# A gated residual layer: f32 gate products throughout, and fewer products for the row coefficients

**Profiler page.** One profiled execution on the slowest core, in us unless ns is written; L12 is line 12 of the kernel. 1 busy time (PEld: TensorE's weight loads), 2 busy tenths in 40 slices (PEclk: granted clock), 3 DMA queues, 4 the chain that ended last, 5 costly groups with the idle time before them and its releaser, 6 DMA issues.

```text
span 68.6 us, 1448 instructions
## 1 busy us (share of the span) xinstructions
PE 59.0 (86%) x399; PEld 51.4 (75%) x399; DVE 48.8 (71%) x199; ACT 49.6 (72%) x176; POOL 42.5 (62%) x88
## 2 busy tenths in 40 slices
PE   4998999999407999999999999999999999967800
PEld 4977689999207999889889888988888877855700
DVE  0065469969993058978988996997899798479510
ACT  0735927999931579999899899899989936931230
POOL 6500000599899505997999699799799965056000
PEclk9999999999996589999999999999999999999999
DMA  0999689799989810019939975992500700702634
GB/s 0 252 292 359 206 335 413 241 323 404 363 232 370 332 72 0 0 74 349 356 139 303 320 287 222 304 392 86 241 0 5 306 0 5 296 14 87 224 125 180
DMA packets 5072, 14.59 MB, mean 213 GB/s; under 512 B 692, under 2 KB 1224, under 8 KB 5064
## 3 DMA queue, kind: packets, MB, share of 16 engines
q1 hardware_dynamic: 4744, 14.20, 57.2%
q10 hardware_dynamic: 320, 0.30, 1.3%
HBM read 10.30 MB, written 4.20 MB: 211 GB/s over the span
## 4 chain that ended last, share of the span: by engine, by line
POOL 43%; PE 14%; ACT 13%; issue 12%; DMA 8%; SPq 2%; DVE 2%; POOLq 1%; DVEq 0%; ACTq 0%
POOL xg L351 18%; POOL rs L367 11%; DMA wg_a<-in_wga 8%; POOL pt L379 5%; PE bank L847 5%; ACT junk_a L470 4%; ACT bank L464 3%; POOL lhs L387 3%; PE bank L873 3%; ACT xT L422 2%; POOL tm L357 2%; POOL tq L358 2%; PE bank L785 2%; PE bank L896 2%; POOL qt L380 1%
## 5 line engine op out<-in xcount | busy, mean ns | idle before, releaser
L351 POOL TENSOR_TENSOR xg<-x_sb,xg_gain 128x512 f32<-128x512 f32 x16 | 20.5, 1301 | 10.0 <-DVE xg_gain L629 10.0
L847 PE MATMUL bank<-wg_x,xT 128*128 128x260 f32 (+2 forms) x72 | 21.7, 392 | 0.0
L616 DVE CUSTOM_DVE_ANT_0 junk_v<-bank,wg_sb 128x256 f32<-128x256 f32 x32 | 13.4, 419 | 6.0 <-ACT bank L464 5.9
L470 ACT ACTIVATE junk_a<-bank,stat 128x256 f32<-128x256 f32 x32 | 15.1, 477 | 3.0 <-PE bank L873 3.0
L873 PE MATMUL bank<-consts_sb,xT 128*128 128x128 f32 x64 | 10.8, 295 | 3.6 <-issue 3.2
L847 PE MATMUL bank<-wg_hi,xT_hi 128*128 128x260 f32 (+2 forms) x28 | 13.6, 484 | 0.0
L649 DVE SCALAR_TENSOR_TENSOR xg<-xg,pt,bank 128x256 f32<-128x256 f32 x30 | 12.9, 475 | 0.6 <-PE bank L889 0.6
L464 ACT ACTIVATE bank<-bank 128x256 f32<-128x256 f32 x32 | 12.5, 390 | 0.0
L847 PEld LDWEIGHTS bank<-wg_x,xT 128*128 128x128 f32 x72 | 11.7, 197 | 0.6 <-DVE z L616 0.3
L873 PEld LDWEIGHTS bank<-consts_sb,xT 128*128 128x128 f32 x64 | 7.5, 148 | 5.8 <-issue 4.4
L422 ACT ACTIVATE xT<-xt_sb,gain 128x512 f32<-128x512 f32 x16 | 11.3, 711 | 0.1
(11 more groups left out here) (103 smaller groups left out, 95.9 us busy)
## 6 DMA issues: line engine op xcount, KB each, us to landing
xt_sb<-in_xt SPq DMA_DIRECT2D x8, 512.0 KB, 5.5
x_sb<-in_x SPq DMA_DIRECT2D x8, 512.0 KB, 6.2
out<-xg SPq DMA_DIRECT2D x6, 512.0 KB, 3.3
out<-xg SPq DMA_DIRECT2D x3, 256.0 KB, 2.0
xg_gain<-late_gain_rows SPq DMA_DIRECT2D x1, 512.0 KB, 7.0
wv_sb<-in_wv SPq DMA_DIRECT2D x1, 256.0 KB, 2.9
wo_sb<-in_wo SPq DMA_DIRECT2D x1, 256.0 KB, 3.3
wg_a<-in_wga SPq DMA_DIRECT2D x1, 256.0 KB, 5.2
```

The source lines that it names most:

```text
L351: pool.tensor_tensor(xg[:, b, at], x_sb[:, x_slot(b), at], xg_gain[:, b:b + 1].to_broadcast([P, step_of, D]), ALU.mult).then_inc(xg_ready, 1)
L470: nc.scalar.activation(junk_a[:, u, i], e_pair(b, u, i // 2)[:, (i % 2) * D:(i % 2 + 1) * D], ACT.Square, bias=stat[:, u, i, mean_at(b):me ...
L616: nc.vector.tensor_tensor_reduce(junk_v[:, i], h_bank[h_at(s * TILES + i)][:, W_AT:W_END], wg2_sb[:], 1.0, 0.0, ALU.mult, ALU.add, accum_o ...
L847: mm(h_bank[h_at(s * TILES + i)][:, cols], x1, w, start=(n == 0), stop=False)
```

**Starting point.**

| what | value |
|---|---|
| time, median of 3 runs | 70.63 us (70.63 to 71.06) |
| the profiled execution | 70.44 us, its span 68.6 us |
| busy: TensorE (PE), VectorE (DVE), ScalarE (ACT), GpSimd (POOL) | 59.0, 48.8, 49.6, 42.5 us |
| 28.2 to 33.9 us, one batch of 5.70 us: PE, DVE, ACT, POOL busy | 5.60, 5.13, 5.49, 5.16 us |
| 17.0 to 22.5 us, 5.50 us: PE, DVE, ACT, POOL busy | 2.34, 4.18, 2.92, 5.11 us |
| granted TensorE clock (share of full) at 17.0 to 22.5, 22.5 to 28.2, elsewhere | 0.88, 0.81, 1.00 |
| a gate tile in batch 0 (two f32 products), start 13.49 to the next work at 14.49 | 1.00 us |
| a gate tile in batch 3 (one f32, three f32r products), start 34.21 to 35.13 | 0.92 us |
| VectorE: combines 0 and 1 of a steady batch end, TensorE's first transposes start | 33.60, 33.75 us |
| GpSimd in the chain of waits that ended last | 43% |

**Computes.**

```python
x = x + mask(cond)[:, None, :] * x                  # one gain per batch and column
v = cond @ Wv.T + bv
attn = v @ Wo.T + bo                                # one row per batch
h1 = gelu(concat([x, attn_b]) @ Wg1.T + bg1)        # 512 tokens x 256 per batch
g = sigmoid(h1 @ Wg2.T + bg2)                       # one number per token
fused = g * attn_b + (1 - g) * x
out = x + layernorm(fused) * gamma + beta
```

**Change tried.** Five things, all in one diff. Every gate block is multiplied in f32 from `xT` and `wg_x`, so the high and low parts of x and of the weights and what writes them are gone. VectorE, not ScalarE, scales block 1 of the next batch, between its first logit and its first combines. GpSimd writes the coefficients of a batch, for both row groups, in one product straight into that batch's own columns of `lhs` instead of three products into a slot. The bracket rows are made in bank 1 instead of bank 6, and what waits for them is no longer the transposes of batch 1 but the first turn of the rows. GpSimd scales x in one instruction a batch and one step later (batch s in step s).

```diff
-XG_PIECES = 2
+XG_PIECES = 1
...
-        lhs = sb("lhs", [P, SLOTS + 1, P])
+        lhs = sb("lhs", [P, BATCH * P])
...
-        gain_bank = [e_bank[2], e_bank[3]]
+        gain_bank, bracket_bank = [e_bank[2], e_bank[3]], bank[1][:, 0:D]
...
+        def lhs_cols(b):
+
+            return lhs[:, b * P:(b + 1) * P]
+
+        def lhs_written(b):
+
+            at, apart = b * (P + TILES * PARTS), Q_ROWS - b * TILES * PARTS
+            return lhs[:, at:at + 2 * apart].rearrange("p (w r) -> p w r", w=2)[:, :, 0:TILES * PARTS].rearrange("p w (i c) -> p w i c", i=TILES)
...
             def offsets(b, u):
 
                 pool.wait_ge(tanh_done, b + 1)
+                if b:
+                    pool.wait_ge(lhs_ready, b)
+                    pool.wait_ge(pt_ready, b)
...
             def factors(b, u):
 
                 base = b * POOL_STEPS
-                if b == LAST:
-                    pool.wait_ge(pool_step, base + 2)
-                    pool.tensor_tensor(tq[:, 1], tm[:], stat[:, u, :, mean_at(b)], ALU.mult).then_inc(pool_step, 1)
+                pool.wait_ge(pool_step, base + 2)
+                pool.tensor_tensor(tq[:, 1], tm[:], stat[:, u, :, mean_at(b)], ALU.mult).then_inc(pool_step, 1)
                 pool.wait_ge(ve_ready, b + 1)
                 pool.tensor_tensor(rs[:], ve[:, u], minus_half[:], ALU.pow).then_inc(pool_step, 1)
-                pool.wait_ge(pool_step, base + 3 + (b == LAST))
+                pool.wait_ge(pool_step, base + POOL_STEPS)
+                pool.tensor_tensor(lhs_written(b), tq[:].unsqueeze(3).to_broadcast([P, 2, TILES, PARTS]),
+                                   rs[:].unsqueeze(1).unsqueeze(3).to_broadcast([P, 2, TILES, PARTS]), ALU.mult).then_inc(lhs_ready, 1)
                 if b >= SLOTS:
                     pool.wait_ge(out_ready, (b - SLOTS + 1) * TILES)
...
                 pool.tensor_tensor(pt[:, u], tm[:], rs[:], ALU.mult).then_inc(pt_ready, 1)
-                pool.tensor_tensor(qt[:], tp, rs[:], ALU.mult).then_inc(pool_step, 1)
-                pool.wait_ge(pt_ready, b + 1)
-                pool.tensor_tensor(
-                    lhs_mu[u][:, :, 0:3], pt[:, u].unsqueeze(2).to_broadcast([P, TILES, 3]),
-                    stat[:, u, :, mean_at(b)].unsqueeze(2).to_broadcast([P, TILES, 3]), ALU.mult).then_inc(lhs_ready, 1)
...
-            pool.wait_ge(s_consts, 16)
-            pool.wait_ge(xg_gain_ready, 1)
-            scaled_x(0)
...
-                if has(s, -1):
...
-                    scaled_x(s + 1)
+                if s < BATCH:
...
+                    scaled_x(s)
...
-            act.wait_ge(s_wgx, 16)
-            act.wait_ge(cov_ready, 2)
-            nc.scalar.activation(wg_hi[:], wg_x[:, 0], ACT.Copy).then_inc(wg_hi_ready, 1)
...
-                    high_k0(s + 1, o)
                     tile(1)
                     whole_k0(s + 1, o)
                     tile(2)
-                    whole_k1(s + 1, o)
...
-                def low_part():
+                def whole_k1():
 
                     b = s + 1
-                    dve.wait_ge(xT_hi_ready, b)
-                    nc.vector.scalar_tensor_tensor(xT_lo[:, o], xt_sb[:, x_slot(b), 0], gain[:, 0, b:b + 1], xT_hi[:, o].bitcast(f32),
-                                                   ALU.mult, ALU.subtract).then_inc(xT_lo_ready, 1)
+                    dve.wait_ge(xt_loaded[x_slot(b)], nth_load(b))
+                    if b >= SLOTS:
+                        dve.wait_ge(e_ready, (b - 1) * PAIR)
+                    nc.vector.tensor_scalar(xT[:, o, 1], xt_sb[:, x_slot(b), 1], gain[:, 1, b:b + 1], None, ALU.mult).then_inc(k1_ready, 1)
...
                     if s == 1:
-                        bracket_rows(0)
                         bracket_rows(1)
...
                     logit(0)
                     if first:
-                        low_weights()
                         x_gains(0)
+                    if s < LAST:
+                        whole_k1()
                     if done:
                         combine(0)
                         combine(1)
-                    if s < LAST:
-                        low_part()
+                    if s == 1:
+                        bracket_rows(2)
                     logit(1)
                     if s == 1:
-                        bracket_rows(2)
                         bracket_rows(3)
...
                     logit(2)
+                    if first:
+                        bracket_rows(0)
...
-                pe.wait_ge(xg_gain_ready, 1)
-                mm(e_bank[2][:, 0:D], perm_r[:], row_parts[:], start=True, stop=True).then_inc(ln_rhs_psum, 1)
+                mm(bracket_bank, perm_r[:], row_parts[:], start=True, stop=True).then_inc(ln_rhs_psum, 1)
...
-                    if first:
-                        factors = [(xT[:, u, k, at], wg_x[:, k, cols]) for k in range(KB)]
-                    else:
-                        hi, lo = xT_hi[:, u, at], xT_lo[:, u, at]
-                        factors = [(xT[:, u, 1, at], wg_x[:, 1, cols]), (hi, wg_hi[:, cols]), (hi, wg_lo[:, cols]), (lo, wg_hi[:, cols])]
+                    factors = [(xT[:, u, k, at], wg_x[:, k, cols]) for k in range(KB)]
...
                     elif s == 1:
-                        pe.wait_ge(ln_rhs_ready, TILES)
-                        pe.wait_ge(xg_gain_ready, 2)
+                        pe.wait_ge(xg_gain_ready, j + 1)
...
                 def rows_turn(b):
 
-                    pe.wait_ge(lhs_ready, (b + 1) * 2)
+                    pe.wait_ge(lhs_ready, b + 1)
                     if b >= 1:
                         pe.wait_ge(lhsT_ready, b)
-                    mm(lhs_bank, lhs[:, lhs_slot(b, b % SLOTS)], ident, start=True, stop=True, is_transpose=True).then_inc(lhs_psum, 1)
+                    else:
+                        pe.wait_ge(ln_rhs_ready, TILES)
+                    mm(lhs_bank, lhs_cols(b), ident, start=True, stop=True, is_transpose=True).then_inc(lhs_psum, 1)
```

More of the change, by code:

```diff
@@ L55 @@
 K_IDENT, K_LANE = 0, P
-K_NEGLO, K_ONEHOT = K_LANE + BATCH, K_LANE + BATCH + 1
-K_PERM = K_ONEHOT + BATCH * BATCH
+K_NEGLO = K_LANE + BATCH
+K_PERM = K_NEGLO + 1
 K_TILE = K_PERM + P
@@ L67, in shape_constants @@
     k[:, K_IDENT:K_IDENT + P] = np.eye(P)
-    k[:, K_ONEHOT:K_PERM] = np.eye(BATCH).reshape(1, -1)
     for half in (0, LO):
@@ L112, in build @@
         cond = cols_sb[:, C_COND:C_COND + KB * BATCH].rearrange("p (k b) -> p k b", k=KB)
-        wg_hi = sb("wg_hi", [P, GATE_COLS], f32r)
-        wg_lo = sb("wg_lo", [P, GATE_COLS], f32r)
         ones = sb("ones", [P, P])
@@ L145, in build @@
         xT = sb("xT", [P, SLOTS, KB, TOKENS])
-        xT_hi = sb("xT_hi", [P, SLOTS, TOKENS], f32r)
-        xT_lo = sb("xT_lo", [P, SLOTS, TOKENS], f32r)
         xg = sb("xg", [P, BATCH, TILES, D])
@@ L168, in build @@
         pt = sb("pt", [P, SLOTS, TILES])
-        qt = sb("qt", [P, TILES])
         xp = sb("xp", [P, TILES // 2, D])
-        lhs = sb("lhs", [P, SLOTS + 1, P])
+        lhs = sb("lhs", [P, BATCH * P])
         lhs_hi = sb("lhs_hi", [P, P], f32r)
         lhsT = sb("lhsT", [P, P], f32r)
-        lhs_mu = [lhs[:, u, Q_ROWS:MU_ROWS].rearrange("p (i c) -> p i c", i=TILES) for u in range(SLOTS + 1)]
         bank = [ctx.enter_context(nc.psum_tensor(f"bank{n}", [P, TOKENS], f32)) for n in range(8)]
@@ L193, in h_last @@
             return max((m for m in range(n) if h_at(m) == h_at(n)), default=-1)
-        def lhs_slot(b, u):
-            return SLOTS if b == BATCH - 1 else u
+        def lhs_cols(b):
[3 more added lines that the diff above has]
+            return lhs[:, at:at + 2 * apart].rearrange("p (w r) -> p w r", w=2)[:, :, 0:TILES * PARTS].rearrange("p w (i c) -> p w i c", i=TILES)
         s_cols, s_consts, s_bg1, s_wg2 = sem("s_cols"), sem("s_consts"), sem("s_bg1"), sem("s_wg2")
@@ L204, in build @@
         stored = sem("stored")
-        cleared = sem("cleared")
+        cleared, lhs_cleared = sem("cleared"), sem("lhs_cleared")
         table_loaded = sem("table_loaded")
@@ L213, in build @@
         a_sum_ready, a_sq_ready, ss_a_psum, ss_a_ready = sem("a_sum_ready"), sem("a_sq_ready"), sem("ss_a_psum"), sem("ss_a_ready")
-        cov_ready, wg_hi_ready, wg_lo_ready = sem("cov_ready"), sem("wg_hi_ready"), sem("wg_lo_ready")
+        cov_ready = sem("cov_ready")
         bias_psum, bias_parts_ready = sem("bias_psum"), sem("bias_parts_ready")
@@ L221, in build @@
         xT_ready, first_k1_ready, k1_ready = sem("xT_ready"), sem("first_k1_ready"), sem("k1_ready")
-        xT_hi_ready, xT_lo_ready = sem("xT_hi_ready"), sem("xT_lo_ready")
         h_ready, stat_ready, gelu_done, z_done = sem("h_ready"), sem("stat_ready"), sem("gelu_done"), sem("z_done")
@@ L309, in step @@
                     sp.wait_ge(k1_ready, max(s - 1, 0))
-                    sp.wait_ge(xT_hi_ready, max(s - 1, 0))
-                    sp.wait_ge(xT_lo_ready, max(s - 1, 0))
                     sp.dma_start(xt_sb[:, x_slot(nxt)], xt_v[nxt]).then_inc(xt_loaded[x_slot(nxt)], 16)
```

(48 more changed lines are left out.)

**Outcome.** The edit saved 6.0% of the run time.

| | before | after |
|---|---|---|
| time, median of 4 runs | 70.84 us (70.63 to 71.06) | 66.62 us (66.34 to 66.81) |
| profiled execution and its span | 70.44, 68.6 us | 66.81, 64.9 us |
| granted TensorE clock, mean over the span | 0.975 | 1.00 |

The ratio is 0.9401, 95% interval 0.9347 to 0.9455: 4.2 us less. In 14 more runs of the kernel before, four kept the full clock and took 69.36 to 69.67 us, nine had 0.975 and took 70.53 to 71.24 us, one had 0.952 and took 72.20 us; so part of the difference is the clock, and against the four at full clock the change is worth 2.8 us.

The account below looks back on a forecast made before the run. It took a steady loop through VectorE, TensorE and ScalarE (5.75 us a batch) to bound the kernel, plus idle time at the start. 70.63 - 4.5 (start) + 2.5 (new scaling) = 68.6 us, range 67.3 to 70.3.

Parts of the forecast that it names:

- the start: Batches 0 and 1: scaling one batch first and no bracket-row wait end batch 1's variance at about 22.5, not 26.76: -4.2 us.
- ScalarE's shorter first batch: At the start, ScalarE has less to do in the first batch: 0.3 us more gained.
- the steady stage: A loop through VectorE, TensorE and ScalarE sets the 5.75 us batch; the new scaling lengthens it: +1.7 to +3.2 us.
- K: VectorE's scaling of block 1, before combines 0 and 1: 0.35 to 0.65 us more in each of five batches.
- dropping the low part gives back almost nothing: Steady loop: the path via gate tile 3 to the second transposes is about as long, 1.84 against 2.0 us.
- TensorE's path from the end of combines 0 and 1 to the second transposes: Steady loop, through gate tile 3: read as 1.84 us, about as long as the low part's path of 2.0 us.
- the 4.5: Total gain forecast at the start: 4.2 us from batch 1's earlier variance plus 0.3 us from ScalarE's first batch.
- GpSimd's saved products only open slack: Steady stage: GpSimd ends its scaling just as the variance wants the port, so fewer products only open slack; no size given.
- The price of the f32 tile: Gate tiles on TensorE: an f32 tile costs 0.08 us more, which TensorE's slack covers.

**Why the forecast of 68.6 us was too high by 2 us.**

**The main cause of the result is the start.** Of the 4.2 us, 3.8 are had with two parts alone, put into the kernel before: GpSimd scales one batch instead of two before the factors of batch 0, and batch 1's transposes no longer wait for the bracket rows (67.00 us with both, 67.94 with the first, 68.29 with the second, from 70.81). Each shortens the stretch in which TensorE stood idle, 3.16 us before. About 1.4 us of it is TensorE's clock, which fell behind that stretch: with nothing but dummy matmuls in it the kernel took 69.42 us. That is also why the two gains, 2.9 and 2.5 us alone, give only 3.8 us together: either of them keeps the clock up. Counted from 69.42 us they are 1.5 and 1.1 us, and 2.4 us together.

**The start was forecast at -4.2 us, and the mechanism held.** The forecast said that two batches scaled in one go (5.37 us) hold up batch 0's variance, that TensorE then idles for 3.16 us, and that batch 1's variance would end at about 22.5 us instead of 26.76. It ended at 23.00 (its last operation starts at 22.84). Counted from the first gate product, which the transfer of the weights had put 0.92 us later in the profile after, the start is 4.67 us shorter (17.78 to 13.11), 0.5 more than forecast.

That the small operation of VectorE waited for GpSimd shows in the durations: `cc`, a 128x4 operation of batch 0's variance, took 1.24 us before and 0.15 us when GpSimd's order was changed alone. The Trainium skill, page "SBUF — State Buffer", section "Who interferes with whom", says that a VectorE instruction with two SBUF inputs and a GpSimd instruction that reads SBUF exclude one another for a whole instruction, whoever starts first going first. The trace agrees: `cc` started at 16.94 and ended at 18.18 us, GpSimd's scaling ended at 18.16.

**ScalarE's shorter first batch was forecast at -0.3 us and gave nothing that shows.** From the first gate product to that of batch 1 it took 6.12 us before (8.81 to 14.93) and 6.11 us after (9.73 to 15.84).

**The failed step is the steady stage.** The forecast had K, VectorE's scaling of block 1, lengthen the loop of variance, combines, transposes and squares in five batches by 2.5 us together, since "dropping the low part gives back almost nothing", and it gave no credit for the scaling that ScalarE no longer does. The six batches from batch 1's variance to batch 7's became 0.17 us longer (34.60 to 34.77). K itself was inside its range, near the low end: it holds VectorE for 0.40 us, where the sum took 0.50, and it is on the loop, since a second one made every batch 0.39 us longer (5.81 to 6.20 us). What the forecast missed is what the rest of the loop gives back, 0.35 us a batch. The middle column is the kernel before with every gate product in f32 and ScalarE still scaling both blocks:

| stretch of one batch | before | f32 gates alone | after |
|---|---|---|---|
| last operation of the variance to the first transposes | 1.44 | 1.43 | 1.75 |
| first to second transposes | 1.69 | 1.55 | 1.60 |
| second transposes to `cc` of the next variance | 2.04 | 2.30 | 1.87 |
| `cc` to the last operation | 0.58 | 0.59 | 0.59 |
| sum | 5.75 | 5.87 | 5.81 |

The middle column shows the two halves of the step. Dropping the parts, with the longer f32 tiles that come with it, made the batch longer, not shorter: ScalarE's scaling of block 1 then stands on the loop, and the squares behind the second transposes start 1.04 us after them. Taking that scaling off ScalarE brings this to 0.63 us and the third row from 2.30 to 1.87, which pays for K in the first row (1.43 to 1.75). So the change moved a scaling from one engine of the loop to another, 0.71 us there for 0.40 us here; the forecast charged only for where it went. GpSimd's part of the change also lies between these two columns; it was not tried alone in the steady stage.

Between the first and the last column, the first row holds K less 0.09 us. The second row is 0.09 us shorter: before, TensorE waited 0.2 us for the combines behind the low part (turn of the rows at 35.13, transposes at 35.44 us; after, 37.67 and 37.78), and the longer f32 gate tiles took half of that back. The forecast read 1.84 us for TensorE's path from the end of combines 0 and 1 to the second transposes (33.60 to 35.44), but this holds that wait; after, the path took 1.65 us (36.13 to 37.78). In the third row 0.09 us lie ahead of ScalarE's squares (0.72 against 0.63 us) and 0.08 us behind them, where VectorE's first small operation had waited for GpSimd (0.49 us before, 0.17 after). Whether the first 0.09 us are ScalarE's or TensorE's was not separated.

**The sum without that step.** 70.63 - 4.5 + 0.2 would have been 66.3 us; measured were 66.6. That the 4.5 comes so near is in part luck: the start gave 0.5 us more than forecast, and ScalarE's 0.3 us did not show. The forecast's remark that GpSimd's saved products only open slack fits the trace in the main: GpSimd's busy time fell by 1.9 us in 12 us of the steady stage and the batch did not shorten, though part of the 0.08 us above may come from it; that saving was not tried alone. The price of the f32 tile, 0.08 us more, is as it was read (0.92 to 1.00 us); f32 products brought no gain in the steady stage.

**What to carry to other kernels.**

When an operation is moved from one engine to another, price both ends: if the old engine is on the loop too, what it stops doing counts against what the new one does. Look for the win where the pipeline fills, not only in the steady stage: here an engine that worked ahead by one batch too many, and a wait put on the wrong consumer, cost more than all the products that were saved (3.8 against 0.4 us). An idle stretch of TensorE may cost twice, once itself and once in the clock that follows; two changes that each cure it then give the clock's part only once, so their gains measured alone do not add up.

**What the runs showed of the hardware.**

TensorE's clock fell after some idle stretches and not after others. In the profile of before TensorE stood idle from about 17.9 to 21.0 us, and the granted clock was 0.56 from 22 to 25 us; with an idle stretch of 1.68 us (GpSimd's order alone) or 1.85 us (f32 gates alone) it was 1.00. The kernel before kept the full clock in four of 14 runs, which took 69.36 to 69.67 us where the nine at a mean clock of 0.975 took 70.53 to 71.24 us. The Trainium skill, page "TensorE: Matmul & The Clock Gate", section "Part 1: The HAM clock gate", has the array at 1.2 or 2.4 GHz by how busy it was, at a moment that varies from run to run of one kernel; the lower clock after the idle stretch and the spread between runs of the same kernel agree.

A VectorE multiplication by a per-partition scalar, f32 in SBUF, 128x512, took 0.48 us, but 2.59 us when GpSimd had begun a 2.48 us multiplication just before it. A wait of this kind is bounded by the instruction it waits for; the kernel before scales x in pieces of 1.28 us, so by estimate the single instruction of the change about doubles the longest one. In the kernel after the scaling starts 0.22 us ahead of GpSimd (13.44 against 13.66 us) and takes 0.48 us:

```profile
13.44 0.48 DVE L589 TENSOR_SCALAR xT<-xt_sb,gain 128x512 f32<-128x512 f32 x1
```
